# Two graph layers and an attention layer on one core: a new order of all operations, other PSUM banks, and weights prepared on two engines

## The chip, the cores and the metric

The kernel runs on one core of a Trainium2 chip. TensorE (PE), VectorE (DVE), ScalarE (ACT) and GpSimd (POOL) each work through a queue of their own; SyncE (SP) issues the DMAs. The metric is the device time of one execution in microseconds, lower is better; the times are medians of several runs.

## The reference

Each of 128 graphs has 128 nodes with 384 features. A layer norm and a ReLU lead into two DIGCN layers, their result is added to x, and a second norm and ReLU lead into an attention layer of 12 heads.

```python
# DIGCN layer, twice
u = einsum('bid,bjd->bij', h, h) / sqrt(D)
delta = softmax(u) * adjacency
attn = delta / (delta.sum(-1) + 1e-10)
hl, hs, hr = h @ wl.T + b_l, h @ ws.T + b_s, h @ wr.T + b_r
ctx = (attn * upper) @ hl + diag(attn) * hs + (attn * lower) @ hr
h = relu(layernorm(ctx) * g + beta)
# attention, with the adjacency as a bias of the scores
a = q @ k.T * SCALE + adjacency      # per head; rows of zeros count as padding
o = softmax(a) @ v
out = x1 + o @ Wo.T + bo
```

## The kernel before

Everything of a graph fits one tile of 128 partitions. A float32 operand of a product is split into a high and a low float16 part, and `three` multiplies high by high, high by low and low by high into the same PSUM bank. The low part is made on VectorE (`h_lo_of`, `qk_lo`, `o_lo_of`) or GpSimd (`probs_lo`, `v_lo_of`), the high part on ScalarE (`h_hi_of`, `qk_hi`, `probs_hi`). A pair of parts goes through one transposing DMA (`turn_h`, `turn_probs`, `turn_o`) issued by SP.

The graphs run through a software pipeline. In one call of `step(t)` each engine works on graph t and on the four or five before it: g1 to g5 are t.back(1) to t.back(5). Graph t gets its first norm, first-layer values, scores and weighing; g1 the second layer's scores and values; g2 the second layer's weighing; g3 the second norm, q, k and head scores; g4 the softmax of the heads and v; g5 the weighing by probabilities, the out projection and the store. `run_pipeline` writes out the steps for the first four pairs of graphs, loops over pairs, and writes out the last ones; `exists` leaves out graphs that aren't there.

Within a step the order on each engine is written out by hand in the five functions named `step`, one per engine, from a planner that reckoned with a duration for each operation. An engine works its queue in that order, and waits at each operation for the semaphores it names. On TensorE each use of a PSUM bank begins with a wait for whoever read its former content: which operation shares a bank with which is set by the tables `u_ps`, `val_ps`, `ctx_ps`, `q_ps` and so on. The banks are eight, the results some thirteen.

The names that matter below: `attn_sides(l)` makes `sides`, the two masked halves of the weights of layer l (L802); `weigh_values(l)` multiplies them with `val` (L1179); `digcn_ctx` and `total` (L842, L823) read that sum; `digcn_scale` (L871) and `shift` (L852) are the rest of the layer norm; `soft_diagonal` (L808) sums the diagonal; `shift_top` (L856), `top_not_zero` (L919) and `head_scores` (L909, VectorE; L1205, TensorE) belong to the heads; `output` (L865) ends a graph. On GpSimd there are `rstd_of` (L473, one column), `self_bias` (L480), `scale_adj` (L487), `residual_and_bias` (L502), `probs_lo` (L509) and `v_lo_of` (L516).

Before the first step the ten weight matrices are loaded (six of DIGCN, four of the heads). VectorE centres the six (`centre_weight`: sum, scale, add; L1053 to L1055), takes the largest magnitude of all ten (`weight_max`, L726), and GpSimd reduces these over the partitions. From them come scales, powers of two. ScalarE makes the high halves of all ten weights (`split_high`, L564) and VectorE the low halves of all ten (`split_low`, L736), before the bias preparation and the first step.

Of the kernel before, what the change touches and what calls it, by code (L numbers as in the profile page):

```python
# [27 lines left out]
ALU = mybir.AluOpType  # L28
# [64 lines left out]
def two_gnn_blocks(nc, x, adj, adj_turned, w_digcn, b_digcn, ln_w, ln_b, w_mha, bv, bo, out):  # L93
# [11 lines left out]
    with ExitStack() as ctx:  # L105
# [122 lines left out]
        weight_in, small_in = [sem(f"weight_in{n}") for n in range(n_weights)], sem("small_in")  # L228
# [8 lines left out]
        scale_step, scales_made, prepared = sem("scale_step"), sem("scales_made"), sem("prepared")  # L237
        w_split_hi, w_split_lo = sem("w_split_hi"), sem("w_split_lo")
# [77 lines left out]
        def _(sp):  # L316
# [79 lines left out]
            for w in range(4):  # L396
                sp.dma_start(wm_raw[:, w, :, :],
                             w_mha[w].rearrange("(c p) e -> p c e", p=128)).then_inc(weight_in[3 * L + w], 16)
# [10 lines left out]
            def step(t):  # L409
# [4 lines left out]
                if g5.exists():  # L414
                    turn_probs(3, g5)
                if g3.exists():
                    load_adj_again(g3)
                if t.exists():
                    if not t.first():
                        load_adj(t)  # L420
                if g5.exists():
                    turn_probs(2, g5)
                    turn_probs(1, g5)
                if t.exists():
                    turn_h(0, val_done[0][RIGHT], t)
# [4 lines left out]
                if g1.exists():  # L430
                    turn_h(1, val_done[1][SELF], g1)
                if g2.exists():
                    load_x_again(g2)
                if g4.exists():
                    turn_probs(0, g4)
                if g5.exists():
                    store(g5)

            sp.wait_ge(bias_split, 1)
# [8 lines left out]
        def _(pool):  # L448
# [70 lines left out]
            def step(t):  # L519
                g1, g2, g3, g4 = t.back(1), t.back(2), t.back(3), t.back(4)  # L520
                if g4.exists():
                    residual_and_bias(g4)
                if t.exists():
                    rstd_of(0, t, ln0_step[2])
                if g3.exists():
                    rstd_of(3, g3, res_step[3])
                if g1.exists():
                    rstd_of(1, g1, squares_made[0])
                if g4.exists():
                    probs_lo(0, g4)  # L530
                if g3.exists():
                    scale_adj(g3)
# [4 lines left out]
                if t.exists():  # L537
                    diagonal_adj(t)
                if g2.exists():
                    rstd_of(2, g2, squares_made[1])  # L540
                if g4.exists():
                    v_lo_of(g4)
                    probs_lo(2, g4)
                    probs_lo(1, g4)
# [13 lines left out]
        def _(act):  # L558

            for tile, src in zip(spread_tiles, spread):  # L560
                act.dma_start(tile[:, :], src.rearrange("(p k) -> p k", p=128)).then_inc(spread_in, 16)
            def split_high(n):
# [96 lines left out]
            def step(t):  # L659
                g1, g2, g3, g4, g5 = t.back(1), t.back(2), t.back(3), t.back(4), t.back(5)  # L660
                if t.exists():
                    h_hi_of(0, ln0_step[3], t)
# [3 lines left out]
                if g4.exists():  # L666
                    head_exps(3, g4)
                if g2.exists():
                    side_values(1, 0, g2)
                if g4.exists():  # L670
                    head_exps(0, g4)
                if g5.exists():
                    o_hi_of(g5)
                if g4.exists():
                    probs_hi(0, g4)
                if g2.exists():
                    self_copy(1, g2)
                if g1.exists():
                    h_hi_of(1, shifted[0], g1)
                if g3.exists():  # L680
                    h_hi_of(2, res_step[4], g3)
                if g4.exists():
                    probs_hi(3, g4)
                if t.exists():
                    self_copy(0, t)
                    graph_exp(0, t)
                if g4.exists():
                    score_sums(0, g4)
                if g2.exists():
                    squares_of(1, g2)  # L690
                if g4.exists():
                    head_exps(2, g4)
                    v_hi_of(g4)
                    probs_hi(2, g4)
                    head_exps(1, g4)
                if g3.exists():
                    qk_hi(0, g3)
                    qk_hi(1, g3)
                if g4.exists():
                    probs_hi(1, g4)  # L700
                    score_sums(1, g4)
                    score_sums(3, g4)
                if t.exists():
                    squares_of(0, t)
                if g4.exists():
                    score_sums(2, g4)

            act.wait_ge(scales_made, 1)
            for n in range(n_weights):
# [6 lines left out]
        def _(dve):  # L716
# [239 lines left out]
            def step(t):  # L956
                g1, g2, g3, g4, g5 = t.back(1), t.back(2), t.back(3), t.back(4), t.back(5)
                if t.exists():
                    input_sums(t)
                if g4.exists():  # L960
                    head_scores(0, g4)
                if t.exists():
                    mean_var_of(0, ln0_step[0], ln0_step[1], t)
                if g3.exists():
                    residual(g3)
                if t.exists():
                    outer_var(0, ln0_step[1], ln0_step[2], t)
                if g4.exists():
                    head_scores(3, g4)
                if t.exists():  # L970
                    normalise(x_in[:, t.parity, :], 0, 0, ln0_step[3], t)
                if g2.exists():
                    soft_max(g2)
                if g5.exists():
                    pad_kept(g5)
# [4 lines left out]
                if g2.exists():  # L980
                    soft_max_scaled(g2)
                if g3.exists():
                    mean_var_of(3, res_step[1], res_step[2], g3)
                if t.exists():
                    h_lo_of(0, t)
# [393 lines left out]
```

## Time and profile before

| | us |
|---|---|
| median of 3 runs | 2771.78 (2769.89 to 2774.5) |
| the profiled execution | 2772.27 |
| its span | 2770.2 |
| PE busy | 2635.9 (95%) |
| DVE busy | 2632.7 (95%) |
| ACT busy | 1987.9 (72%) |
| POOL busy | 1306.8 (47%) |

The span runs from the first to the last instruction. Busy time is the union of an engine's instructions. Matmuls are pipelined, so the records of neighbouring ones overlap: the distance between two starts says more than a duration. The same holds for VectorE and ScalarE, where an instruction's start can lie some hundredths ahead of the last one's end. A timeline row ends, in brackets, with the engine's idle time before it and who ended it. TensorE starts at 70.8 us, and the stretch after that and the last 70 us are less full than the rest.

### The profile page before, as it was taken

The page shows a single profiled execution, that of the slowest core. Times are in us where ns is not written, and L with a number is a line of the kernel's source. Part 1 is how long each engine was busy: PE and PEld are TensorE (multiplying, and loading weights), DVE is VectorE, ACT ScalarE, POOL GpSimd, SP SyncE. Part 2 cuts the span into 40 slices and gives each one's busy share as a digit, 9 for nine tenths or more (in the row PEclk, how much of TensorE's full clock was granted, in tenths as well). Part 3 has the DMA queues.
Part 4 walks back from the last instruction along what each step waited for, and adds up shares of the span by engine and source line. Part 5 has one row for each costly group of instructions (what it writes and reads, how often), then busy time and mean ns, then how long its engine had stood idle before and what let it go on. Part 6 is the DMA issues. An engine that isn't in the chain of part 4 may idle for free.

```text
span 2770.2 us, 94614 instructions
## 1 busy us (share of the span) xinstructions
PE 2635.9 (95%) x29184; PEld 1815.0 (66%) x29184; DVE 2632.7 (95%) x9943; ACT 1987.9 (72%) x7563; POOL 1306.8 (47%) x1686
## 2 busy tenths in 40 slices
PE   0799999999999999999999999999999999999995
PEld 0466666666666666666666666666666666666663
DVE  8599999999999999999999999999999999999994
ACT  1277777777777777777777777777777777777775
POOL 0155455454454454544544545545445445454442
PEclk9999999999999999999999999999999999999997
DMA  3266555455455555554555555545555555455553
GB/s 115 46 103 120 109 108 121 103 114 115 105 118 111 107 117 107 113 116 105 117 110 107 120 107 109 120 103 116 113 106 119 110 108 118 105 117 113 105 111 73
DMA packets 917516, 301.99 MB, mean 109 GB/s; under 512 B 830563, under 2 KB 917478, under 8 KB 917478
## 3 DMA queue, kind: packets, MB, share of 16 engines
q1 hardware_dynamic: 916758, 301.51, 51.5%
q8 instruction: 18, 0.29, 0.0%
q14 instruction: 20, 0.16, 0.0%
q10 hardware_dynamic: 720, 0.01, 0.0%
HBM read 74.86 MB, written 25.17 MB: 36 GB/s over the span
## 4 chain that ended last, share of the span: by engine, by line
PE 92%; DVE 4%; issue 2%; DMA 1%; POOL 0%; ACT 0%; SPq 0%; DVEq 0%; POOLq 0%; ACTq 0%
PE bank L1142 26%; PE bank L1144 25%; PE bank L1143 25%; PE bank L1179 12%; PE bank L1205 3%; DVE k_lo L890 1%; PE bank L1172 1%; PE bank L1159 1%; DVE bounds L726 0%; DMA hT<-h_split 0%; DMA oT<-o_split 0%; DVE wd_raw L1055 0%; DVE wd_lo L736 0%; DVE w_sum L1053 0%; POOL prob_hl L509 0%
## 5 line engine op out<-in xcount | busy, mean ns | idle before, releaser
L1142 PE MATMUL bank<-wd_hi,hT 128*128 128x384 f16 x2304 | 754.3, 327 | 78.3 <-DMA hT<-h_split 78.3
L509 POOL TENSOR_TENSOR prob_hl<-prob,prob_hl 128x384 f16<-128x384 f32 x512 | 540.5, 1056 | 503.8 <-ACT prob_hl L645 503.7
L1143 PE MATMUL bank<-wd_lo,hT 128*128 128x384 f16 x2304 | 753.0, 327 | 0.0
L1144 PE MATMUL bank<-wd_hi,hT 128*128 128x384 f16 x2304 | 752.9, 327 | 0.0
L602 ACT ACTIVATE prob<-score_neg,shifted_top 128x128 f32<-128x128 f32 x1536 | 499.3, 388 | 113.0 <-DVE shifted_top L856 113.0
L909 DVE CUSTOM_DVE_ANT_0 score_neg<-bank,adj_s,scl 128x128 f32<-128x128 f32 x1536 | 453.8, 343 | 2.7 <-issue 2.6
L612 ACT ACTIVATE score_junk<-score_neg 128x128 f32<-128x128 f32 x1536 | 450.5, 298 | 0.0
L473 POOL TENSOR_TENSOR rstd<-var,half_neg 128x1 f32<-128x1 f32 x256 | 158.2, 618 | 513.5 <-DVE var L752 513.5
L1142 PE MATMUL bank<-hT,wm_hi 128*128 128x128 f16 x2304 | 395.4, 220 | 0.0
L1143 PE MATMUL bank<-hT,wm_hi 128*128 128x128 f16 x2304 | 395.3, 220 | 0.0
L1144 PE MATMUL bank<-hT,wm_lo 128*128 128x128 f16 x2304 | 395.1, 220 | 0.0
L1179 PE MATMUL bank<-val,sides 128*128 128x386 f32 x1024 | 383.1, 496 | 6.6 <-issue 6.6
L1142 PEld LDWEIGHTS bank<-wd_hi,hT 128*128 128x128 f16 x2304 | 225.3, 98 | 227.5 <-issue 82.7
L572 ACT ACTIVATE h_split<-h_nat 128x384 f16<-128x384 f32 x384 | 185.3, 515 | 211.2 <-DVE h_nat L760 206.5
L1144 PEld LDWEIGHTS bank<-wd_hi,hT 128*128 128x128 f16 x2304 | 225.9, 98 | 150.3 <-issue 1.9
L1143 PEld LDWEIGHTS bank<-wd_lo,hT 128*128 128x128 f16 x2304 | 225.8, 98 | 144.9 <-issue 29.5
L772 DVE SCALAR_TENSOR_TENSOR h_split<-h_nat,h_split 128x384 f16<-128x384 f32 x384 | 293.0, 763 | 9.5 <-ACT h_split L572 9.4
L612 ACT ACTIVATION_READ_ACCUMULATOR score_junk<-score_neg 128x1 f32 x1536 | 292.4, 190 | 0.0
L645 ACT ACTIVATE prob_hl<-prob 128x384 f16<-128x384 f32 x512 | 260.9, 510 | 0.1
L473 POOL TENSOR_TENSOR rstd<-squares,half_neg 128x1 f32<-128x1 f32 x256 | 157.5, 615 | 175.4 <-ACT square_junk L593 175.4
L1179 PEld LDWEIGHTS bank<-val,sides 128*128 128x128 f32 x1024 | 182.0, 191 | 85.4 <-issue 4.8
L593 ACT ACTIVATE square_junk<-ctx_sb 128x386 f32<-128x386 f32 x256 | 133.1, 520 | 139.3 <-DVE ctx_sb L842 138.8
(162 smaller groups left out, 7249.4 us busy)
## 6 DMA issues: line engine op xcount, KB each, us to landing
x_in<-in_x SPq DMA_DIRECT2D x128, 192.0 KB, 2.6
x_res<-in_x SPq DMA_DIRECT2D x128, 192.0 KB, 2.7
out<-out_sb SPq DMA_DIRECT2D x128, 192.0 KB, 2.0
adj_in<-in_adj_turned SPq DMA_DIRECT2D x128, 64.5 KB, 2.0
adj_late<-in_adj SPq DMA_DIRECT2D x128, 64.0 KB, 2.3
pT<-prob_hl SPq DMA_TRANSPOSE x512, 2.9
hT<-h_split SPq DMA_TRANSPOSE x384, 2.7
wd_raw<-in_w_digcn SPq DMA_DIRECT2D x6, 576.0 KB, 7.7
```

The source lines that it names most:

```text
L473: pool.tensor_tensor(rstd[s][:, :], (squares[s - 1] if s in (1, 2) else var2[s])[:, :], half_neg[:, :], ALU.pow).then_inc(rstd_made[s], 1)
L509: pool.tensor_tensor(prob_hl[:, r, 1], prob[:, r], prob_hl[:, r, 0], ALU.subtract).then_inc(prob_lo_made[r], 1)
L572: act.activation(h_split[s][:, 0, :], h_nat[s][:, :], ACT.Relu).then_inc(hT_hi_made[s], 1)
L602: ins = act.activation(prob[:, r, c, :], score_neg[:, r, c, :], ACT.Exp, bias=shifted_top[:, r, c:c + 1], scale=-1.0)
L612: ins = act.activation(score_junk[:, r, c, :], score_neg[:, r, c, :], ACT.Copy, accum_out=score_sum[:, r, c:c + 1])
L645: act.activation(prob_hl[:, r, 0], prob[:, r], ACT.Copy).then_inc(prob_hi_made[r], 1)
L772: dve.scalar_tensor_tensor(h_split[s][:, 1, :], h_nat[s][:, :], 0.0, h_split[s][:, 0, :], ALU.max, ALU.subtract).then_inc(hT_lo_made[s], 1)
L909: ins = dve.tensor_tensor_reduce(score_neg[:, r, c, :], s_ps[r][:, c * 128:(c + 1) * 128], adj_s[:, :], s_scale_neg, HIGHEST, ALU.add, ALU ...
L1142: pe.matmul(out_ap, a_hi, b_hi, start=first, stop=False)
L1143: pe.matmul(out_ap, a_hi, b_lo, start=False, stop=False)
L1144: return pe.matmul(out_ap, a_lo, b_hi, start=False, stop=last)
L1179: ins = pe.matmul(ctx_ps[l][:, 0:D + 2], sides[l][:, side, :], val[l][:, side, :], start=side == 0, stop=side == 1)
```

## The change

The PSUM tables are other ones, and the five `step` functions have a new order, with TensorE's waits for banks to match. The first graph's norm is taken out of its step and put into the preparation. The centring of the six DIGCN weights moves to ScalarE (sum and shift per block of 384 columns, each with a wait); VectorE's maximum is taken of the raw weight, and the scale's bound is doubled to cover the centred one. The four head weights count on one semaphore. The low halves of the six DIGCN weights come after the bias work, those of the head weights after graph 0's step. Cut to its core (functions not shown change only their place in the list):

```diff
-        u_ps = [banks[0][:, 0:128], banks[5][:, 0:128]]
-        expT_ps = banks[3][:, 0:128]
-        val_ps = [(banks[2], banks[7], banks[5]), (banks[1], banks[2], banks[6])]
-        ctx_ps = [banks[5], banks[1]]
-        q_ps, k_ps, v_ps = banks[7], banks[4], banks[5]
-        s_ps = [banks[7], banks[4], banks[0], banks[3]]
-        pv_ps = banks[6][:, 0:H * (HD + 1)]
-        wo_ps = banks[4][:, 0:D]
+        u_ps = [banks[3][:, 0:128], banks[1][:, 0:128]]
+        expT_ps = banks[1][:, 0:128]
+        val_ps = [(banks[1], banks[1], banks[6]), (banks[7], banks[5], banks[6])]
+        ctx_ps = [banks[7], banks[7]]
+        q_ps, k_ps, v_ps = banks[2], banks[4], banks[4]
+        s_ps = [banks[0], banks[3], banks[2], banks[4]]
+        pv_ps = banks[5][:, 0:H * (HD + 1)]
+        wo_ps = banks[6][:, 0:D]
...
+            def centre_weight(n):
+
+                raw = weight(wd_raw, wm_raw, n)
+                act.wait_ge(weight_in[n], 16)
+                for c in range(C):
+                    ins = act.activation(score_junk[:, c].rearrange("p c n -> p (c n)"), raw[:, c, :], ACT.Copy, accum_out=w_sum[:, n, c:c + 1])
+                ins.then_inc(w_centre_step, 1)
+                act.wait_ge(w_centre_step, 3 * n + 1)
+                act.activation(w_mean_neg[:, n, :], w_sum[:, n, :], ACT.Copy, scale=-1.0 / D).then_inc(w_centre_step, 1)
+                act.wait_ge(w_centre_step, 3 * n + 2)
+                act.wait_ge(bounds_made, n + 1)
+                for c in range(C):
+                    ins = act.activation(raw[:, c, :], raw[:, c, :], ACT.Identity, bias=w_mean_neg[:, n, c:c + 1])
+                ins.then_inc(w_centre_step, 1)
...
+            for n in range(3 * L):
+                centre_weight(n)
+            h_hi_of(0, ln0_step[3], Graph(0, 0, B - 1))
             act.wait_ge(scales_made, 1)
+            act.wait_ge(w_centre_step, 9 * L)
...
             def weight_max(n):
 
-                dve.wait_ge(weight_in[n], 16)
                 if n < 3 * L:
-                    centre_weight(n)
+                    dve.wait_ge(weight_in[n], 16)
+                else:
+                    dve.wait_ge(heads_in, 16 * 4)
...
+            g0 = Graph(0, 0, B - 1)
+            input_sums(g0)
+            mean_var_of(0, ln0_step[0], ln0_step[1], g0)
+            outer_var(0, ln0_step[1], ln0_step[2], g0)
...
+            normalise(x_in[:, 0, :], 0, 0, ln0_step[3], g0)
...
+            h_lo_of(0, g0)
+            for n in range(3 * L):
+                split_low(n)
             dve.wait_ge(prepared, 1)
             run_pipeline(dve, step)
```

The new order in a full step, engine by engine (the number after a name is r, l or n as in the code):

- TensorE: weigh_by_probs g5, transpose_exp g2, project_v g4, weigh_values 1 g2, graph_scores 0 t, node_values 0 SELF, RIGHT and LEFT t, project_out g5, project_qk 0 and 1 g3, weigh_values 0 t, graph_scores 1 g1, head_scores g3, value_biases g1, node_values 1 SELF, RIGHT, LEFT g1. Ahead of value_biases it waits for total_step of graph t (bank 7).
- VectorE: input_sums t, soft_max g2, mean_var t, head_scores 0 g4, outer_var t, head_scores 3, residual g3, normalise t, soft_max_scaled, residual_sums, shift_top 3 and 0, h_lo 0 t, mean_var 3, soft_diagonal 1 g2, outer_var 3, pad_kept g5, head_scores 1, attn_sides 1 g2, inverse_sums g5, normalise g3, inverse_kept, rest_of_total 1, shift_top 1, head_outputs g5, adj_sides t, digcn_scale 0 g1, o_lo g5, h_lo 2 g3, head_scores 2 g4, total 1 g2, shift 0 g1, digcn_ctx 1 g2, side_values RIGHT t, shift_top 2, h_lo 1 g1, v_biased g4, side_values LEFT t, output g5, digcn_scale 1 g2, soft_diagonal 0 t, top_not_zero g4, attn_sides 0 t, shift 1 g2, rest_of_total 0, qk_lo 0 and 1 g3, digcn_ctx 0 t, total 0 t.
- ScalarE: score_sums 3 g5, squares 0 g1, self_copy 1 g2, score_sums 1 g5, h_hi 0 t, side_values RIGHT g2, graph_exp 1 g2, side_values LEFT g2, head_exps 0 g4, h_hi 2 g3, probs_hi 0, o_hi g5, head_exps 1, probs_hi 1, self_copy 0 t, head_exps 3, h_hi 1 g1, probs_hi 3, graph_exp 0 t, score_sums 2, squares 1 g2, head_exps 2, probs_hi 2, score_sums 0, qk_hi 0 g3, v_hi g4, qk_hi 1 g3.
- GpSimd: rstd 0 t, rstd 3 g3, rstd 1 g1, diagonal_adj t, probs_lo 0 g4, self_bias t, probs_lo 3, probs_lo 1, rstd 2 g2, probs_lo 2, residual_and_bias g3, scale_adj g3, v_lo g4. Before, it was: residual_and_bias g4, rstd 0, rstd 3, rstd 1, probs_lo 0, scale_adj, self_bias, probs_lo 3, diagonal_adj, rstd 2, v_lo, probs_lo 2, probs_lo 1.
- SP: load_x, turn_probs 1, load_adj, load_x_again, turn_probs 0 and 2, load_adj_again, turn_h 0, turn_o, turn_h 2, turn_h 1, turn_probs 3 (g4), store.

## Rows read from the trace of the kernel before

**Rows 1.** Busy time by engine in one stretch; (x): instructions; last clock, DMA

```profile
1000.00:2000.00 1000.00, 994.65 (x11090) 687.71 (x11089) 979.72 (x3747) 749.60 (x2866) 494.71 (x633) 1.00 0.53 111
```

**Rows 2.** One line, head scores, 190 to 2700 us: durations, first, last start

```profile
L1205 PE MATMUL bank<-k_hi,q_hi x1464: 211/214/225, 193.7 to 2680.7; 32*128 32x128 f16 x183
```

**Rows 3.** Timeline of TensorE, one step: start us, us, line, operation, count

```profile
1016.01 0.24 PE L1205 MATMUL bank<-k_hi,q_hi 32*128 32x128 f16 x4
...
1030.23 0.33 PE L1142 MATMUL bank<-wm_hi,oT 128*128 128x384 f16 x1
...
1031.70 0.22 PE L1142 MATMUL bank<-hT,wm_hi 128*128 128x128 f16 x1
...
1034.71 1.52 PE L1179 MATMUL bank<-val,sides 128*128 128x386 f32 x4
1036.16 0.34 PE L1159 MATMUL bank<-bias_hi,bias_one 32*128 32x384 f16 x3
1036.72 0.24 PE L1205 MATMUL bank<-k_hi,q_hi 32*128 32x128 f16 x4 [0.22 <-DVE k_lo L890]
```

**Rows 4.** Timeline of VectorE in the same step

```profile
1016.12 0.61 DVE L842 SCALAR_TENSOR_TENSOR ctx_sb<-self_val,row,bank 128x384 f32<-128x384 f32 x1
...
1025.44 0.55 DVE L954 TENSOR_TENSOR o_split<-o_nat,o_split 128x384 f16<-128x384 f32 x1
1025.91 0.89 DVE L856 TENSOR_SCALAR shifted_top<-top_neg 128x3 f32<-128x3 f32 x1
...
1032.29 0.60 DVE L865 SCALAR_TENSOR_TENSOR out_sb<-bank,scl,x_bo 128x384 f32<-128x384 f32 x1
...
1033.34 1.11 DVE L802 TENSOR_TENSOR sides<-e_u,side_adj 128x256 f32<-128x256 f32 x1
```

**Rows 5.** Two lines of VectorE, whole run: count, ns min/median/max

```profile
L802 DVE TENSOR_TENSOR sides<-e_u,side_adj x128: 407/1109/1119, 79.5 to 2677.0; 128x256 f32<-128x256 f32 x128
...
L808 DVE CUSTOM_DVE_ANT_0 diag_junk<-e_u,ident,adj_diag x256: 334/350/1093, 79.2 to 2705.5; 128x128 f32<-128x128 f32 x128
```

**Rows 6.** Timeline of GpSimd in the same step

```profile
1025.80 0.98 POOL L509 TENSOR_TENSOR prob_hl<-prob,prob_hl 128x384 f16<-128x384 f32 x1 [3.13 <-ACT prob_hl L645]
...
1033.29 0.89 POOL L516 TENSOR_TENSOR v_lo<-v_sb,v_hi 128x384 f16<-128x384 f32 x1 [0.60 <-ACT v_hi L657]
...
1036.76 1.00 POOL L502 TENSOR_TENSOR x_bo<-x,bo_b 128x384 f32<-128x384 f32 x1
```

**Rows 7.** The chain that ended last, in order of time, first 100 us

```profile
6.50 1.36 DVE w_sum L1053
...
33.25 6.40 DVE bounds L726 x5
...
42.69 8.07 DVE wd_lo L736 x6
...
64.33 0.56 DVE stats L742
...
70.82 0.48 PE bank L1142
...
88.60 0.48 PE bank L1142
```

**Rows 8.** Loads of the head weights: first and last issue, us to landing

```profile
L397 SPq DMA_DIRECT2D wm_raw<-in_w_mha x4: 963/1460/2332, 5.2 to 10.1; - x4
...
DMA to landing us min/median/max: 10.7/10.9/11.5
```

**Rows 9.** The page's DMA issues: KB each, us to landing

```profile
hT<-h_split SPq DMA_TRANSPOSE x384, 2.7
```

**Rows 10.** Timeline of ScalarE in the same step

```profile
1031.83 0.97 ACT L602 ACTIVATE prob<-score_neg,shifted_top 128x128 f32<-128x128 f32 x3
1032.70 0.51 ACT L657 ACTIVATE v_hi<-v_sb 128x384 f16<-128x384 f32 x1
1033.12 0.51 ACT L645 ACTIVATE prob_hl<-prob 128x384 f16<-128x384 f32 x1
```

More of the change, by code:

```diff
@@ L414, in step @@
                 if g5.exists():
-                    turn_probs(3, g5)
+                    turn_probs(1, g5)
+                if t.exists():
+                    if not t.first():
+                        load_adj(t)
+                if g2.exists():
+                    load_x_again(g2)
+                if g5.exists():
+                    turn_probs(0, g5)
+                    turn_probs(2, g5)
                 if g3.exists():
@@ L660, in step @@
                 g1, g2, g3, g4, g5 = t.back(1), t.back(2), t.back(3), t.back(4), t.back(5)
+                if g5.exists():
+                    score_sums(3, g5)
+                if g1.exists():
+                    squares_of(0, g1)
+                if g2.exists():
+                    self_copy(1, g2)
+                if g5.exists():
+                    score_sums(1, g5)
                 if t.exists():
-                    h_hi_of(0, ln0_step[3], t)
+                    if not t.first():
+                        h_hi_of(0, ln0_step[3], t)
                 if g2.exists():
@@ L958, in step @@
                 if t.exists():
-                    input_sums(t)
+                    if not t.first():
+                        input_sums(t)
+                if g2.exists():
+                    soft_max(g2)
+                if t.exists():
+                    if not t.first():
+                        mean_var_of(0, ln0_step[0], ln0_step[1], t)
                 if g4.exists():
@@ L962, in step @@
                 if t.exists():
-                    mean_var_of(0, ln0_step[0], ln0_step[1], t)
+                    if not t.first():
+                        outer_var(0, ln0_step[1], ln0_step[2], t)
+                if g4.exists():
+                    head_scores(3, g4)
                 if g3.exists():
@@ L966, in step @@
                 if t.exists():
[L967 to L971, printed above, removed]
+                    if not t.first():
+                        normalise(x_in[:, t.parity, :], 0, 0, ln0_step[3], t)
                 if g2.exists():
[L973 to L975 removed]
+                    soft_max_scaled(g2)
                 if g3.exists():
@@ L1017, in step @@
                 if g4.exists():
-                    v_biased(g4)
+                    head_scores(2, g4)
+                if g2.exists():
+                    total(1, g2)
+                if g1.exists():
+                    shift(0, g1)
+                if g2.exists():
+                    digcn_ctx(1, g2)
+                if t.exists():
+                    side_values(0, 1, t)
+                if g4.exists():
+                    shift_top(2, g4)
                 if g1.exists():
                     h_lo_of(1, g1)
+                if g4.exists():
+                    v_biased(g4)
                 if t.exists():
                     side_values(0, 0, t)
-                if g4.exists():
-                    shift_top(2, g4)
-                if g2.exists():
-                    digcn_ctx(1, g2)
-                    total(1, g2)
-                if t.exists():
-                    side_values(0, 1, t)
-                    adj_sides(t)
-                    soft_diagonal(0, t)
-                if g4.exists():
-                    top_not_zero(g4)
                 if g5.exists():
@@ L1103, in _ @@
             own(dve.tensor_tensor(val1, val1, s_h1, ALU.mult))
-            for n in range(n_weights):
-                split_low(n)
             for l in range(L):
```

253 lines of the change are left out of this document (119 added, 134 removed).

## The prediction

> **What bounds the kernel now.** I read the table of stretches first. In a thousand microseconds of the loop TensorE is busy for 994.65 and VectorE for 979.72 [rows 1]: two engines at their limit, ScalarE and GpSimd well below. The four-group matmul of the head scores comes once per graph: 1464 records of one form, 12 per graph, so 122 graphs between 193.7 and 2680.6 us [rows 2], a period of 2486.9 / 121 = 20.55 us. What TensorE still loses is small. The timeline shows one step in which the heads waited for k_lo: 1016.01 to 1036.72 is 20.71 us with a wait of 0.29 (the bias matmuls start at 1036.16 and take 0.27 in starts) [rows 3]. Without it a step is 20.42 to 20.43: that is the floor, for every matmul stays. All that the order could win is 0.12 x 124, about 15 us.
>
> Then I asked why VectorE is late for k_lo. Shortly before it the product of e_u with side_adj takes 1.11 us [rows 4]; the same form takes 407 ns at its fastest and 1109 in the median [rows 5]. It began at 1033.34 while GpSimd ran a subtract, 1033.29 to 1034.18 [rows 6], and ended 0.27 us after GpSimd's. The shift of top_neg, three columns, took 0.89 behind a subtract that had been issued at 1025.80, when o_split was still running on VectorE [rows 4, 6]: at the end of VectorE's instruction the waiting GpSimd one got its turn, and VectorE's next waited it out. The diagonal sum shows it too: 350 ns in the median, 1093 at most [rows 5]. So an instruction of VectorE with two inputs in SBUF (or a small f32 tensor_scalar) and a GpSimd tensor instruction exclude each other, and they take turns.
>
> The Trainium skill (SBUF — State Buffer, Who interferes with whom) says that the two share a port pair, that whichever starts first holds it for the whole instruction, and that the other is blocked. That speaks against this change: a planner that only lengthens reckoned times doesn't know whose turn it is. By that rule each meeting costs up to a whole GpSimd instruction, about 1 us; without it, nothing. The trace agrees, with the 1.11 and 0.89 above.
>
> **The prologue.** VectorE centres and bounds weight after weight; the last five maxima start at 33.25, take 6.40 and end at 39.65 [rows 7]. Six centrings of sum, scale and add go to ScalarE; what is left per weight is one maximum of 1.28 us (6.40 / 5). The weights no longer wait for VectorE but for DMA: the last head weight is issued at 10.1 and takes 10.7 to 11.5 to land [rows 8]: 20.8 to 21.6. Since all four now count on one semaphore, their maxima start there: 21 + 5.1 = 26.1 instead of 39.6, 13.5 us earlier. Then the ten low halves: 8.07 us for six [rows 7], so 1.34 each and 5.4 for four. They stood ahead of the bias work and of the first graph's statistics. The first matmul (70.82 [rows 7]) now needs the transposed h of graph 0, made during the prologue, and only two low halves. From the end of the maxima: 11.2 for scales, biases and other small work (39.65 to 64.33 [rows 7] less 13.5 of low halves), 0.5 for h_lo, then the larger of a transpose (2.7 [rows 9]) with its hand-overs and two low halves (2.7), some 2.9: 26.1 + 11.2 + 0.5 + 2.9 = 40.7. So the first matmul comes 30 us earlier. VectorE is held for four more low halves to about 45, and for the last four after graph 0. Graph 1 then starts near 61 where it started at 88.60 [rows 7]: 27 us kept. (From the first graph's VectorE work, which ends about when the four low halves and its own small steps let it, near 50, plus 5.4 and the chain from statistics to transpose, as long as from 64.33 to 70.82 [rows 7].) I take 27. ScalarE's own centring is not in this trace: three passes with a sum, a scale, three passes with a bias per weight. From the nearest rows, 0.42 us for a pass of 384 [rows 10] and 0.1 to 0.2 for each read or handshake, it is 3.2 to 3.6, and from the first landing near 6.5 (where VectorE's first instruction on a weight starts, 6.50 [rows 7]) six of them end at 26 to 28, level with the scales. If each were 5 us, 36.5: the gain would be 18. At best it is 31.
>
> **The loop.** TensorE's blocks keep their lengths, only their order changes. By starts: each 384-wide projection 1.46 (out projection 1030.23 to 1031.70), q and k 3.01 together (to 1034.71), the first weighing 1.45 (to 1036.16) [rows 3]. With the other blocks at their lengths in the same timeline (their sum is the 20.43), in the new order from the start of a step: probabilities 0 to 0.92, transpose and v to 2.52, second-layer weighing to 3.82, scores, self, right and left to 8.72, out projection to 10.19, q and k to 13.21, first-layer weighing to 14.66, second-layer scores, heads, biases to 16.06, three projections to 20.43. The wait on k_lo now has 0.50 of scores in place of 0.27 of biases behind the weighing, so that stall goes (-0.12 per step). What is late next: the biases now wait for VectorE's total, as bank 7 is shared. From the end of the weighing that is digcn_ctx (0.61 [rows 4]), the one-column total and three hand-overs, about 1.1 us, and TensorE has 1.12 of work (0.50 of scores, 0.62 of heads): nothing if VectorE is on time, and any lateness after it is paid in full.
>
> VectorE has to deliver sides (first layer) by 13.21. The out projection ends at 10.19; output can start at 10.39. In the old order two instructions lay between its start and that of sides (1032.29 to 1033.34, 1.05 [rows 4]). Now soft_diagonal (350 ns in the median [rows 5], 0.28 to the next start) and top_not_zero (about 0.1) lie there too: free of meetings sides would end at 10.39 + 1.05 + 0.28 + 0.1 + 0.41 = 12.2, 0.9 early. But GpSimd's queue in this place is new. Before, v_lo (0.89) was alone ahead of sides, and the residual add (1.00) came at 1036.76, beside instructions of VectorE that read PSUM [rows 6]. Now prob_lo 2, the residual add and the scaling of adj stand back to back; the last two need nothing later than output. prob_lo 2 follows ScalarE's queue behind self_copy (6.4): two exps and one sum of 0.87 each (the sum priced as the exps, of the same shape), some five passes at 0.42 [rows 10]: 6.4 + 2.6 + 2.1 = 11.1. So it is pending at about 11.2, in the middle of digcn_scale. By turns: digcn_scale ends 11.5, prob_lo 2 to 12.4, soft_diagonal 12.7, residual add 13.7, top_not_zero, sides to 14.16: TensorE waits until 14.3, 1.1 late. Then the adj scaling (0.4), shift, q_lo, k_lo and total: the biases come another 0.1 late. The period is 20.43 + 1.2 = 21.6. Two coincidences make it worse: self_bias and shift of layer 0 fall due within 0.02 us of each other near 6.55 (if GpSimd is first, 0.9 more through rstd and digcn_scale), and whether the adj scaling gets its turn ahead of sides (0.4, and 0.5 at the heads): 22.5. If only one of the meetings falls in this place, its 0.9 is covered by the 0.9 of slack, and two cost about 0.5. I take 21.8, near the lower table, as the upper one hangs on hundredths. That is +1.25 x 122 = 152 us. A second-order cost, TensorE's clock falling with the pauses, I put at nothing: it stood at 1.00 in the loop [rows 1]. ScalarE's and SP's new orders keep their transfers ahead of need: o_split is ready at 5.1 and lands after about 2.7 [rows 9], needed at 8.72; h of layer 1 later has over a microsecond. The drain is reordered alike; I put it at 0, within 5 either way.
>
> **The sum.** The profiled execution has 2772.27 us, of which the span is 2770.2; the median of the three runs is 2771.78, the same to 0.02%. 2772.3 - 27 + 152 = 2897.
>
> **The rivals.**
> 1. The meetings fall as harmlessly as now, and TensorE runs at its floor: the other side. One mechanism: GpSimd's pending instruction gets no turn between back-to-back VectorE instructions in the tail before sides, or prob_lo 2 comes after sides. For it: the old order carries its stretches at 0.12 above the floor, and VectorE's 20.1 us a step (979.72 of 1000 [rows 1]) contain at least the 0.7 of sides. Decides from: fewer than one blocked microsecond between output and sides. 2772 - 27 - 15 = 2730; with half the prologue's doubts 2725 to 2750. Against: the 0.89 row. By the skill's rule above it would need luck in every step, as the pattern repeats.
> 2. Two meetings there, or a smaller one: +0.2 to +0.9 a step, 2772 - 27 + 24 to 110: 2769 to 2855, middle 2810.
> 3. Side by side is not side by side: ScalarE's centring sets the prologue. It adds up to 9 us to any of these: it doesn't change the sign of either main case.
>
> **Chances.** Forecast case (2855 to 2985) 0.49; rival 1 0.35; rival 2 0.16, of which 0.02 below and 0.03 within 0.2%. A measurement can tell about 0.2% (5.5 us) from no change. Faster 0.36, same 0.04, slower 0.60. The range has to reach rival 1, and leaves out the worst table's end: 2725 to 2980. The forecast case's own range is 2855 to 2985.
>
> **What would show it.** First matmul near 40 us and graph 1 near 61 shows the prologue. The period between head scores: 21.8, or 20.45 in rival 1. A wait of TensorE's first-layer weighing (val and sides) on sides, of a microsecond, shows the step; stretched soft_diagonal, sides or digcn_scale beside GpSimd's residual add show the cause. I am wrong if VectorE's sides keep 0.42 us and TensorE stays above 99%.

## The result and the profile after

| | before | after |
|---|---|---|
| median, us | 2771.61 (4 runs, 2769.89 to 2774.5) | 2862.14 (4 runs, 2862.12 to 2862.42) |
| span of the profiled execution | 2770.2 | 2860.4 |
| PE busy | 2635.9 (95%) | 2668.0 (93%) |
| DVE busy | 2632.7 (95%) | 2644.9 (92%) |
| first matmul | 70.82 | 41.27 |
| graph 1's first matmul | 88.60 | 64.29 |
| one step | 20.55 | 21.48 |

The changed kernel is slower: ratio 1.0326, 95% interval 1.0308 to 1.0344, or 90.5 us. The forecast was 2897, in a range of 2725 to 2980.

The table of stretches, the same stretch as in [rows 1]:

```profile
1000.00:2000.00 1000.00, 964.44 (x10630) 660.34 (x10628) 950.63 (x3581) 730.86 (x2751) 488.46 (x606) 1.00 0.51 107
```

And the head scores' line as in [rows 2], now L1244:

```profile
L1244 PE MATMUL bank<-k_hi,q_hi x1452: 211/214/225, 190.9 to 2768.7; 32*128 32x128 f16 x182
```

No engine is at its limit any more: TensorE has lost 30 us of the thousand and VectorE 29, at an unchanged clock of 1.00. 1452 records are 121 graphs, so a step is 2577.8 / 120 = 21.48 us, 0.93 longer. The chain of the first 110 us shows the other term (start, us, what), to be read against [rows 7]:

```profile
10.86 1.35 DVE bounds L753
...
37.74 0.48 DVE h_split L799
...
41.27 0.27 PE bank L1181
...
64.29 0.26 PE bank L1181
```

The two terms close the sum: 64.29 - 88.60 = -24.3 for the prologue, 0.93 x 122 = +113.5 for the loop, together +89.2 of the 90.5. What is left, about 1, is drain.

Where a step loses its microsecond is read from the tail of one step. The columns of the timelines are start, us, engine, line and operation. VectorE:

```profile
1019.20 1.23 DVE L879 TENSOR_TENSOR h_nat<-ln_t,lnb 128x384 f32<-128x384 f32 x1
...
1023.26 0.62 DVE L892 SCALAR_TENSOR_TENSOR out_sb<-bank,scl,x_bo 128x384 f32<-128x384 f32 x1 [0.36 <-PE bank L1183]
1024.15 0.62 DVE L898 SCALAR_TENSOR_TENSOR ln_t<-ctx_sb,rstd,lnw 128x384 f32<-128x384 f32 x1 [0.28 <-POOL rstd L476]
1024.69 1.01 DVE L835 CUSTOM_DVE_ANT_0 diag_junk<-e_u,ident,adj_diag 128x128 f32<-128x128 f32 x1
...
1025.63 0.96 DVE L946 TENSOR_SCALAR top_nonzero<-top_neg 128x12 f32<-128x12 f32 x1
1026.50 0.41 DVE L829 TENSOR_TENSOR sides<-e_u,side_adj 128x256 f32<-128x256 f32 x1
1026.83 0.75 DVE L879 TENSOR_TENSOR ln_out<-ln_t,lnb 128x384 f32<-128x384 f32 x1
```

GpSimd in the same step:

```profile
1019.02 0.99 POOL L483 TENSOR_TENSOR self_val<-self_raw,bias_b 128x384 f32<-128x384 f32 x1 [1.64 <-ACT self_raw L639]
...
1024.63 0.92 POOL L512 TENSOR_TENSOR prob_hl<-prob,prob_hl 128x384 f16<-128x384 f32 x1 [0.51 <-ACT prob_hl L664]
1025.51 1.04 POOL L505 TENSOR_TENSOR x_bo<-x,bo_b 128x384 f32<-128x384 f32 x1
1026.51 0.66 POOL L490 TENSOR_TENSOR adj_s<-adj_late,scl 128x128 f32<-128x128 f32 x1
```

TensorE:

```profile
1027.01 1.54 PE L1218 MATMUL bank<-val,sides 128*128 128x386 f32 x4 [0.88 <-issue]
```

The low half of the third probabilities (prob_lo 2, 1024.63 to 1025.55) and the diagonal sum behind it end within 0.15 us of each other; the residual add (to 1026.55) and top_nonzero likewise. Both VectorE instructions wait out a GpSimd one: 0.35 and 0.16 us of work take 1.01 and 0.96. Sides, which came up at 1026.50, was 0.01 ahead of the adj scaling at 1026.51 and kept its 0.41. TensorE's first-layer weighing, which needs sides, starts 0.1 behind it. The waits of TensorE in the thousand microseconds (us in total, times, longest):

```profile
PE bank L1218 <- issue: 32.2, 47, 0.9
PEld bank L1181 <- DVE val L859: 12.2, 23, 0.5
```

The weighing waits in every step, 0.88 and 0.50 in turn, 0.69 in the mean. The second row is the other meeting: in every second step self_bias (1019.02) is ahead of h_nat (1019.20), which takes 1.23 instead of 0.54, and val RIGHT behind it lets the out projection start late.

### The profile page after: what moved, and what is told of

It reads as the page before. It is cut to its first block, busy times and chain, and to the rows that moved or that the text cites. A ratio compares the mean times of both kernels' runs of the same rounds, so it can differ in the third digit from the quotient of the medians.

```text
span 2860.4 us, 94911 instructions
## 1 busy us (share of the span) xinstructions
PE 2668.0 (93%) x29184; PEld 1821.3 (64%) x29184; DVE 2644.9 (92%) x9926; ACT 2045.0 (71%) x7623; POOL 1346.0 (47%) x1686
## 4 chain that ended last, share of the span: by engine, by line
PE 52%; DVE 29%; issue 14%; ACT 2%; DVEq 2%; DMA 1%; POOL 0%; SPq 0%; ACTq 0%; POOLq 0%
PE bank L1181 15%; PE bank L1183 14%; PE bank L1182 14%; PE bank L1218 7%; DVE score_neg L936 4%; DVE h_nat L879 2%; DVE diag_junk L835 2%; DVE top_nonzero L946 2%; DVE h_nat L787 2%; DVE sides L829 1%; DVE ln_out L879 1%; PE bank L1244 1%; DVE ctx_sb L869 1%; DVE ln_t L898 1%; DVE top_neg L936 1%
## 5 line engine op out<-in xcount | busy, mean ns | idle before, releaser
L476 POOL TENSOR_TENSOR rstd<-var,half_neg 128x1 f32<-128x1 f32 x256 | 140.7, 549 | 811.2 <-DVE var L779 811.2
L591 ACT ACTIVATE h_split<-h_nat 128x384 f16<-128x384 f32 x384 | 199.9, 521 | 199.8 <-DVE h_nat L787 154.8
L483 POOL TENSOR_TENSOR self_val<-self_raw,bias_b 128x384 f32<-128x384 f32 x128 | 152.9, 1195 | 236.4 <-ACT self_raw L639 236.4
L1181 PEld LDWEIGHTS bank<-hT,wm_hi 128*128 128x128 f16 x2304 | 226.5, 98 | 8.5 <-issue 0.3
```

Of the source, the lines that this page charges most:

```text
L476: pool.tensor_tensor(rstd[s][:, :], (squares[s - 1] if s in (1, 2) else var2[s])[:, :], half_neg[:, :], ALU.pow).then_inc(rstd_made[s], 1)
L483: pool.tensor_tensor(self_val[l][:, :], self_raw[:, :], bias0_b[:, SELF, :], ALU.add).then_inc(self_made, 1)
L591: act.activation(h_split[s][:, 0, :], h_nat[s][:, :], ACT.Relu).then_inc(hT_hi_made[s], 1)
L1181: pe.matmul(out_ap, a_hi, b_hi, start=first, stop=False)
```

## The experiments

Two theories stood at first. Theory A: turns at what VectorE and GpSimd share cost the time, in the places named. Theory B: VectorE is simply full in the new order, and the long instructions show it without causing it.

### The residual add taken out of the tail

In GpSimd's step, as the kernel before had it:

```diff
     def step(t):
+                if g4.exists():
+                    residual_and_bias(g4)
...
-                if g3.exists():
-                    residual_and_bias(g3)
```

> The new kernel with one GpSimd instruction moved: residual_and_bias stands at the head of the step (for g4), where it was before the change. Theory A (VectorE and GpSimd exclude each other by turns, between output and sides): top_not_zero is no longer held for 0.95 us by the residual add but only for some 0.4 by the scaling of adj, so the step falls from 21.48 to about 20.9 us and the time to about 2790. Theory B (VectorE is simply full, with the order's chain of waits too long, wherever GpSimd's work stands): nothing changes, 2862.

Measured: 2811.53 us, ratio to the kernel before 1.0140 (1.0110 to 1.0169); a step 2507.1 / 119 = 21.07. One GpSimd instruction of a microsecond, moved on an engine that is busy for half of the time, is worth 50.6 us. Two tiles in the thousand microseconds (count, ns min/median/max, first and last start), and behind them a row of TensorE's waits in the same stretch:

```profile
L836 DVE CUSTOM_DVE_ANT_0 diag_junk<-e_u,ident,adj_diag x95: 350/1001/1010, 1008.2 to 1997.6; 128x128 f32<-128x128 f32 x95
...
L947 DVE TENSOR_SCALAR top_nonzero<-top_neg x48: 353/355/356, 1009.2 to 1998.5; 128x12 f32<-128x12 f32 x48
```
```profile
PE bank L1245 <- DVE k_lo L918: 10.2, 23, 0.5
```

The prob_lo 2 still holds the diagonal sum. Top_nonzero now waits out the shorter adj scaling (0.36 us where it took 0.96). It gained less than expected, since v_lo has moved up and meets ln_out in every second step, so that k_lo is late for the heads: the 23 waits of the last row. A meeting taken away lets the next one move into its place.

### prob_lo 2 behind v_lo as well

In GpSimd's step, on top of the edit before:

```diff
     def step(t):
-                if g4.exists():
-                    probs_lo(2, g4)
...
                     v_lo_of(g4)
+                    probs_lo(2, g4)
```

> As e1, and prob_lo 2 also stands behind v_lo, as before the change. Theory A: soft_diagonal, top_not_zero and sides are all free of GpSimd (at most the scaling of adj, 0.4, meets one), TensorE waits for none of them, the step is 20.43 to 20.6 us and the time 2730 to 2750. Theory B: 2862 again.

Measured: 2756.45 us, ratio 0.9936 (0.9914 to 0.9959), a step 2474.3 / 120 = 20.62. This is 0.6% faster than the kernel before, a small gain, but the whole interval lies below 1. The same two tiles as in the first experiment:

```profile
L835 DVE CUSTOM_DVE_ANT_0 diag_junk<-e_u,ident,adj_diag x97: 337/347/353, 1008.3 to 1997.3; 128x128 f32<-128x128 f32 x97
...
L946 DVE TENSOR_SCALAR top_nonzero<-top_neg x49: 160/165/172, 1008.6 to 1997.6; 128x12 f32<-128x12 f32 x49
```

The stretch as a whole:

```profile
1000.00:2000.00 1000.00, 996.53 (x11049) 686.14 (x11048) 917.82 (x3725) 763.69 (x2870) 476.27 (x632) 1.00 0.53 111
```

Both held instructions are free in all steps. VectorE does more work per microsecond than in the changed kernel (3725 instructions in the stretch against 3581) and yet is busy for 33 us less. So the busy time of VectorE had contained waiting, and theory B falls: VectorE was not full. Of the held instructions that the weighing or the out projection waits for, h_nat is left, with 1248 ns at most and 545 in the median: it is held in every second step.

### One more GpSimd instruction in the tail: one that reads

In GpSimd's step of the changed kernel:

```diff
                 if g3.exists():
+                    pool.tensor_tensor(spare[:, :], bo_b[:, :], bo_b[:, :], ALU.add)
                     residual_and_bias(g3)
```

> The new kernel with one needless GpSimd instruction between prob_lo 2 and the residual add: bo_b + bo_b into a spare tile, two inputs of 384 columns read from SBUF, about 1.0 us. GpSimd is busy 47% of the time, so by its own load nothing changes. Theory A: one more turn, so sides is held too, the step becomes about 22.4 us and the time 2860 + 0.95 x 121 = about 2975. Theory B: 2862 within 5.

Measured: 2893.17 us, ratio 1.0434 (1.0404 to 1.0464), a step 2499.9 / 115 = 21.74. That is 31 us above the changed kernel, where A had expected 113 and B nothing. The timeline of the tail, both engines in one:

```profile
1013.08 1.07 POOL L513 TENSOR_TENSOR prob_hl<-prob,prob_hl 128x384 f16<-128x384 f32 x1 [0.54 <-ACT prob_hl L666]
1013.29 1.00 DVE L837 CUSTOM_DVE_ANT_0 diag_junk<-e_u,ident,adj_diag 128x128 f32<-128x128 f32 x1
1014.11 0.87 POOL L546 TENSOR_TENSOR spare<-bo_b 128x384 f32<-128x384 f32 x1
...
1014.23 0.78 DVE L948 TENSOR_SCALAR top_nonzero<-top_neg 128x12 f32<-128x12 f32 x1
1014.92 0.41 DVE L831 TENSOR_TENSOR sides<-e_u,side_adj 128x256 f32<-128x256 f32 x1
```

TensorE's waits in the thousand microseconds:

```profile
PE bank L1220 <- issue: 23.7, 46, 0.7
PE bank L1246 <- DVE k_lo L919: 20.3, 46, 0.6
```

The extra add took the residual's turn ahead of top_nonzero. The residual then came up at 1014.94, and sides, 0.02 ahead of it, went first. So the added turn fell on ln_out (1.35 us), behind sides: the weighing waits no longer than before (0.52 in the mean, 0.69 in the changed kernel), and the heads wait 0.44 for k_lo instead, which they hadn't done. My expectation had put the turn on sides. The price of one more instruction depends on what stands at the boundary at which it gets its turn.

### Two more GpSimd instructions that only write

In the same place, without the add:

```diff
                 if g3.exists():
+                    pool.memset(spare[:, :], 0.0)
+                    pool.memset(bias_rows[:, :], 0.0)
                     residual_and_bias(g3)
```

> The new kernel with two needless GpSimd memsets of 384 columns in the same place (0.42 us each, they only write). Theory A, where what excludes is the reading of SBUF: the memsets hold nobody, and they put the residual add off until top_not_zero and sides have passed; it then meets shift of layer 1. More work on GpSimd makes the kernel faster: a step of about 20.6 to 20.9 us, 2755 to 2790. If any GpSimd instruction excluded VectorE, it would be slower, 2900 or more. Theory B: 2862.

Measured: 2791.28 us, ratio 1.0059 (1.0037 to 1.0082), a step 2483.9 / 119 = 20.87. More work on GpSimd, and 71 us less than the changed kernel.

The timeline of the tail, both engines in one:

```profile
1021.55 0.41 POOL L546 MEMSET spare<- 128x384 f32 x1
...
1021.69 0.66 DVE L949 TENSOR_SCALAR top_nonzero<-top_neg 128x12 f32<-128x12 f32 x1
1021.77 0.58 DVE L832 TENSOR_TENSOR sides<-e_u,side_adj 128x256 f32<-128x256 f32 x1
1021.91 0.42 POOL L547 MEMSET bias_rows<- 128x384 f32 x1
1022.10 0.54 DVE L882 TENSOR_TENSOR ln_out<-ln_t,lnb 128x384 f32<-128x384 f32 x1
1022.29 1.22 POOL L506 TENSOR_TENSOR x_bo<-x,bo_b 128x384 f32<-128x384 f32 x1
```

The records of top_nonzero and sides both last until the second memset ends (1022.35 against 1022.33): 0.66 and 0.58, where they take 0.16 and 0.41 alone. But they don't keep VectorE: sides starts 0.08 behind top_nonzero, ln_out 0.33 behind sides, as in the changed kernel, and ln_out runs with its usual 0.54. The residual comes up only behind ln_out, when sides is through, and now it is the residual that waits: its 1.22 us contain the last 0.35 of ln_out. This run rules out that the amount of GpSimd work is what costs. 2791.28 is just above A's range (2755 to 2790), the step of 20.87 at its upper end. The prob_lo 2 still holds the diagonal sum here, and self_bias still holds h_nat in every second step (1248 ns at most).

### The shift ahead of the self bias: the last meeting that TensorE waits for

In VectorE's step, on top of both moves of GpSimd:

```diff
     def step(t):
+                if g1.exists():
+                    shift(0, g1)
                 if g4.exists():
                     head_scores(2, g4)
                 if g2.exists():
                     total(1, g2)
-                if g1.exists():
-                    shift(0, g1)
```

> This is e2_prob_lo2_last with one more move: VectorE's shift of layer 0 (L981 in the changed kernel) goes ahead of its head scores of the third round and the total of the second layer, so that it and the normalised activation right behind it (h_nat, L879) no longer come up together with GpSimd's self_bias. In e2 every second h_nat takes 1.25 us and every other 0.54, and the output projection starts 0.3 us late in each second step; the step takes 20.62 us there. Theory A (a VectorE instruction that comes up behind a waiting GpSimd instruction on the shared port is held for the whole of it, and TensorE waits for what hangs on it): h_nat takes 0.54 in every step, the output projection is on time, the step falls to between 20.43 and 20.50 us, the whole to 2733 to 2742 us. Rival B (the 0.3 us is slack that TensorE would lose elsewhere in the step anyway, as its sequencer or the k_hi wait takes it): h_nat is freed, the step stays at 20.6 and the time at 2753 to 2758 us. Rival C: the earlier shift delays the head scores, ScalarE's exponentials get late by 0.2 us, and the time rises to 2770 to 2780 us.

Measured: 2737.49 us, ratio 0.9886 (0.9869 to 0.9902), 19 us below the version with the two moves of GpSimd, and a step of 2495.1 / 122 = 20.45.

```profile
L879 DVE TENSOR_TENSOR h_nat<-ln_t,lnb x49: 543/545/548, 1016.6 to 1998.1; 128x384 f32<-128x384 f32 x49
```

```profile
1000.00:2000.00 1000.00, 1000.00 (x11162) 693.32 (x11161) 905.97 (x3769) 766.26 (x2882) 471.55 (x636) 1.00 0.53 112
```

The first row is the tile h_nat, the second the stretch as a whole. TensorE is busy for 1000.00 of 1000 us: the order is at its floor, with the new PSUM banks. Not every meeting is gone. The product that makes o_split is held in every step, 1203 ns at least where the kernel before had 554 at most, and TensorE waits for nothing.

The three moves together take 124.6 us from the changed kernel, (21.48 - 20.45) x 122 = 125.7 by the steps. This version beats both kernels.

### The same shift in the changed kernel alone

The diff is the one above, with GpSimd's order left as the change has it.

> The changed kernel with nothing but VectorE's shift of layer 0 moved ahead of the head scores of the third round and the total of the second layer (the move that e5 makes on top of e2). It prices the meeting of GpSimd's self_bias with h_nat (L879, 0.54 or 1.25 us in turn, every second step) by itself. Theory A (the out projection starts 0.3 us late in every second step, and the tail of the step hangs on it): h_nat takes 0.54 in every step, diag_junk and top_nonzero stay held (1.0 and 0.95), the step falls by 0.15 to 0.2 from 21.48, the whole to 2838 to 2845 us. Rival B (the tail waits for the meetings behind output whatever the out projection does): 2858 to 2864 us.

Measured: 2821.41 us, ratio 1.0188 (1.0171 to 1.0205), a step 2598.0 / 123 = 21.12. The tail's two held instructions stay (1007 ns at most for the diagonal sum, 957 in the median for top_nonzero), h_nat is free, and the step gets shorter by 0.36, twice what I had expected. The weighing's row among TensorE's waits:

```profile
PE bank L1218 <- issue: 23.7, 47, 0.5
```

With self_bias out of the way the weighing waits 0.50 in every step, where it was 0.88 in every second. The row counts from the end of the record before. Those records are 0.22 long and start 0.06 apart, so by its start the weighing comes some 0.66 late (0.50 and 0.16), and that is all that this step of 21.12 is above the 20.45 of the floor.

The meeting costs twice: once at val and the out projection, and once more further down. In the changed kernel ScalarE waits for the held h_nat, and the high half of probabilities queued behind it is late; so are the low halves and the rstd on GpSimd that follow, and ln_t waits 0.28 for that rstd. Two rows of the changed kernel's waits show the ends of this chain, and neither stands in the run with the shift moved:

```profile
ACT h_split L591 <- DVE h_nat L879: 16.9, 23, 0.7
DVE ln_t L898 <- POOL rstd L476: 6.4, 23, 0.3
```

I had only counted the first. The second price is paid only while the tail is full: with the two moves of GpSimd made before, the same waits stand in the trace (17.7 and 6.8 us), and the same shift gained 0.17 a step (20.62 to 20.45) and not 0.36. So how the 1.03 above the floor is split between the tail and the self bias hangs on which is taken away first: 0.67 and 0.36, or 0.86 and 0.17.

### prob_lo 2 behind v_lo in the changed kernel alone

The diff is that of the second experiment alone, with the residual left in the tail.

> The changed kernel with nothing but GpSimd's low halves of the third round of probabilities moved from ahead of the residual to behind v_lo, the residual left where it is (e2 moved both). Theory A (each waiting GpSimd instruction takes its turn, whichever it is): the residual now comes up right behind GpSimd's rstd at the same moment as VectorE's ln_t (L898), holds it to about 1.4 us, adj scaling holds diag_junk to 0.7 to 0.9, v_lo holds top_nonzero to about 1.2, and the step stays within 21.2 to 21.6 us, the whole 2830 to 2875 us. Rival B (only the wait for ScalarE's third high halves lines the three up, so that without it they pass in VectorE's own waits): diag_junk 0.35, top_nonzero 0.16, a step of 20.6 to 20.9 us, 2755 to 2790 us.

Measured: 2820.14 us, ratio 1.0184 (1.0167 to 1.0201), a step 2594.7 / 123 = 21.10: below A's bounds by a tenth of a microsecond a step, and far above B's. VectorE in one step:

```profile
1030.58 1.09 DVE L834 CUSTOM_DVE_ANT_0 diag_junk<-e_u,ident,adj_diag 128x128 f32<-128x128 f32 x1
...
1032.21 1.24 DVE L878 TENSOR_TENSOR ln_out<-ln_t,lnb 128x384 f32<-128x384 f32 x1
```

And in the next:

```profile
1051.72 1.35 DVE L897 SCALAR_TENSOR_TENSOR ln_t<-ctx_sb,rstd,lnw 128x384 f32<-128x384 f32 x1 [0.28 <-POOL rstd L476]
1053.00 0.48 DVE L834 CUSTOM_DVE_ANT_0 diag_junk<-e_u,ident,adj_diag 128x128 f32<-128x128 f32 x1
```

In one step the residual holds ln_t, as A had it; in the other it holds the diagonal sum, and v_lo holds ln_out. The meetings have changed partners and have not gone. A gain of 42 us came all the same. The weighing now waits for sides in every second step only (7.1 us in 24 waits, where it was 32.2 in 47), and the heads wait for k_lo in the other (10.3 us in 23).

### Sides ahead of the held instructions

In VectorE's step of the changed kernel:

```diff
     def step(t):
+                if t.exists():
+                    attn_sides(0, t)
                 if g5.exists():
                     output(g5)
...
-                if t.exists():
-                    attn_sides(0, t)
```

> The changed kernel with attn_sides of the first layer moved ahead of output on VectorE, so that TensorE's weighing of the first layer no longer waits for the 3 meetings of VectorE and GpSimd behind output (diag_junk 1.01, top_nonzero 0.96, ln_out up to 1.25 us). Theory A (the held instructions are the cost, and the wait only shows it): the weighing's wait of 0.96 us goes, the held instructions stay as long as they are, and k_lo behind them makes the heads' scores wait 0.4 to 0.6 us and the biases 0.1: a step of about 21.0 us, the whole 2800 to 2810 us. Rival B (the place of sides alone is the cost): the step falls to 20.6 us or less, the whole to 2750 to 2760 us. Rival C (the wait moves to k_lo whole): 21.4 us and 2855 us.

Measured: 2786.69 us, ratio 1.0063 (1.0046 to 1.0079), a step 2544.5 / 122 = 20.86. That is 13 below A's lower bound and 27 above B's upper one. Two tiles of VectorE, and a row of TensorE's waits:

```profile
L829 DVE TENSOR_TENSOR sides<-e_u,side_adj x48: 1071/1077/1087, 1017.5 to 1998.7; 128x256 f32<-128x256 f32 x48
...
L946 DVE TENSOR_SCALAR top_nonzero<-top_neg x48: 954/957/964, 1000.1 to 1980.4; 128x12 f32<-128x12 f32 x48
```

```profile
PE bank L1244 <- DVE k_lo L917: 10.4, 24, 0.4
```

Sides itself is held now, for 0.66 us beyond its 0.41, and top_nonzero still is. Three instructions are held by a GpSimd one for over half a microsecond (sides, top_nonzero and still the diagonal sum, 1011 ns at most), where it was two, and yet the kernel is 75 us faster: what counts is what TensorE waits for. The wait of the weighing has gone, and one for k_lo, in every second step, has come. It is smaller than A had it, as ln_out is no longer held (545 ns in the median).

### The preparation alone

The kernel before with its own five orders and banks, and the new preparation.

```diff
+            def centre_weight(n):
...
-                    centre_weight(n)
+            g0 = Graph(0, 0, B - 1)
+            input_sums(g0)
...
+            for n in range(3 * L):
+                split_low(n)
```

> The kernel before with its own order of the steps, its own PSUM banks and its own waits on TensorE, and only the new preparation: ScalarE centres the weights while VectorE takes the maxima and sums the first input, and VectorE and GpSimd prepare the first activation ahead of the steps. It measures one of the two terms of the sum by itself. By the prediction's working the first matmul comes at about 41 us instead of 70.8, and with the step unchanged at 20.55 us 24 to 27 us are kept: 2745 to 2750 us. Rival (the preparation only trades places with work of the first two steps, which the order of the steps then waits for): less than 10 us is kept, 2762 to 2772 us.

Measured: 2744.96 us, ratio 0.9911 (0.9895 to 0.9928), 24.1 us gained, with the step at 2543.0 / 124 = 20.51. From its chain, the first matmuls of graphs 0 and 1:

```profile
41.08 0.48 PE bank L1174
...
63.42 0.48 PE bank L1174
```

The terms add: the change as a whole costs 90.5, so the new orders and banks cost 90.5 + 24.1 = 114.6, against the 113.5 worked out from the steps. The three moves turn these 114.6 into a gain of 7.5 (2744.96 to 2737.49).

## Why the prediction came out as it did

**The floor.** Predicted 20.42 to 20.43 per step with nothing late; the version without the last meeting that TensorE waits for has 20.45 and no idle TensorE. Right.

**The prologue.** The first matmul was put at 40.7 and came at 41.27. Graph 1 was put near 61, came at 64.29, and 24.3 us of the 27 were kept. The centring on ScalarE nearly fits its bounds. From the timeline of ScalarE:

```profile
7.65 0.52 ACT L571 ACTIVATE score_junk<-wd_raw 128x384 f32<-128x384 f32 x1 [3.09 <-DMA wd_raw<-in_w_digcn]
...
11.08 0.51 ACT L571 ACTIVATE score_junk<-wd_raw 128x384 f32<-128x384 f32 x1
...
26.61 1.63 ACT L578 ACTIVATE wd_raw<-wd_raw,w_mean_neg 128x384 f32<-128x384 f32 x3
28.92 6.98 ACT L583 ACTIVATE wd_hi<-wd_raw,scl 128x1152 f16<-128x1152 f32 x6 [0.27 <-DVE scl L1136]
```

3.43 per weight, where 3.2 to 3.6 were taken, and 28.2 for the end of the sixth, where 26 to 28 were. The 3.3 us too few are in the term "graph 1", which I had built from VectorE's end near 50 and the chain behind it.

**The stall on k_lo and the shared bank.** No wait for k_lo and none at the biases stands among TensorE's waits in the changed kernel: both steps held. The 0.1 us that the loop term had put at the biases didn't come. In the version at the floor the shared bank 7 costs nothing, as said for a VectorE that is on time.

**The tail.** The mechanism is the one predicted, with the partners predicted: prob_lo 2 ahead of the diagonal sum and the residual ahead of top_nonzero and the weighing waiting on sides. By the Trainium skill (SBUF — State Buffer, Who interferes with whom), whichever engine starts first holds the shared port pair for its whole instruction. The held instructions agree: 1.01 and 0.96 us in place of 0.35 and 0.16, ending 0.15 and 0.04 behind GpSimd's. Sides kept its 0.41 in every step, which was one half of the sign of being wrong; the other half, TensorE above 99%, didn't come (96%).

**The step that failed** is the size of the loop term: "the period is 20.43 + 1.2 = 21.6" and from it "I take 21.8". Two errors in it went against each other. The tail by itself was put at 1.2 a step and is 0.67 (21.12 with the self bias out of the way, against 20.45): of the 1.9 us of turns that I priced (0.9 and 1.0), the two held instructions lose 1.45 (1.00 - 0.35 and 0.96 - 0.16), as a held instruction ends within 0.15 of GpSimd's. These 0.45 and the 0.1 at the biases make up the 0.53. Against that, the meeting of self_bias with the shift, which I had called a coincidence of 0.02 us and left to an upper table, is there in every second step and costs 0.36 in the mean with the tail as it is, some 41 us. The other coincidence, the adj scaling ahead of sides, fell the harmless way by 0.01 us. Together 1.03 above the floor instead of 1.37, and 113.5 us for the loop instead of 152. Of these 38.5 us too many, 2.7 are offset by the prologue's smaller gain and 1 by the drain: the 35 us between 2897 and 2862.

That 2862 lies in the forecast case's own range, 2855 to 2985, is luck. It lies 7 us above the lower end, and with the two meetings of the tail alone, as this case had them, the time is 2821.41, outside it. The meeting that brought the rest had a share in the forecast only by the 0.2 between 21.6 and 21.8, which stood for both coincidences. The working also priced the same thing twice: its table makes two meetings ahead of sides 1.1 late, while the sentence behind it says that two cost about 0.5, and rival 2 has two at +0.9 at most. The runs have 0.67 above the floor, between the two.

**The rivals.** Rival 1 (the floor, 2730) doesn't describe the changed kernel, but with three moves it does: 2737.5. None of the three moves takes work away: it was a matter of what comes up ahead of sides and of val, and not of the amount of work. Rival 2 has the number of meetings that the tail showed (two), and contains the 2821.41 of the tail alone; its ceiling of 2855 falls short of the changed kernel, as it left out the self bias. Rival 3: ScalarE's centring ended 0.7 us ahead of the high halves, level with the scales, and set nothing that can be seen.

## What to carry to other kernels

Ahead of any order of VectorE and GpSimd, look for GpSimd tensor instructions that come up in the stretch between a TensorE result and the VectorE instruction that TensorE waits for next: each one there may cost most of its length (here 0.65 and 0.80 of about 1 us), though GpSimd is half idle in the averages. A held instruction that nothing waits for, as o_split here, costs nothing. A cheap test is to move GpSimd's instructions whose results aren't needed soon; here two such moves and one of a VectorE instruction were worth 125 us of 2862. A VectorE that is busy for 95% may be waiting for a part of it: compare one form's fastest duration with its median before calling it full.

## What the runs showed that I had not expected

- The order of two instructions that come up within 0.01 to 0.02 us of each other can be kept from step to step: sides went first in all steps of the changed kernel between 1000 and 2000 us (410 to 414 ns). The self bias alternated: in one step it started 0.18 ahead of h_nat (1019.02 and 1019.20), in the next 0.01 behind it (1040.85 and 1040.84). A near tie wasn't noise here; it was one case, or the two in turn.
- Write-only work on GpSimd can make a kernel faster: two memsets of 0.4 us in the right place took 71 us off, by delaying an add until sides had passed.
- Beside two memsets VectorE's instructions started when they were due, and ln_out took its usual 0.54 us; but two records were stretched, a tensor_scalar of twelve f32 columns to 0.66 (0.16 alone) and sides behind it to 0.58 (0.41 alone). Why their ends come so late, no run here tells.
